# The logarithm's three rows in one transfer on ACT's queue instead of three on SP's

## The diff under test

One transfer moves the three rows, issued by ACT after its own copy has ended, where SP issued one for each row. The semaphore lse_landed counts 16 for an octet in place of 48. The timetable has the step on ACT with a cost of 0.75 and a lag of 2.0, and its paces and shifts have other values, so the order of steps on all engines changes.

```diff
-        FIRST, PACE_A, FIRST_F, PACE_F, AHEAD = 24.3, (15.0, 25.2), 76.0, 9.72, 23.6
+        FIRST, PACE_A, FIRST_F, PACE_F, AHEAD = 24.3, (17.0, 25.2), 76.0, 9.72, 23.4
...
-  SHIFT: down_t=19, share=10, down_o=14, log=19, att=-6, t0=-2, weigh=4, s1=-14, top=3, exp1=1
+  SHIFT: down_t=23, share=2, down_o=16, log=27, att=-10, t0=-10, weigh=12, s1=-22, top=5, exp1=3, lset=-2, pickWT=-8
...
-                step("sp", "lrow", s, k, cost=1.6, aim=aim, after=[("lcopy", s, k)])
+                step("act", "lrow", s, k, cost=0.75, aim=aim, after=[("lcopy", s, k)], lag=2.0)
...
-                elif kind == "lrow":
-                    s, k = key
-                    need("lse_evac", octet(s, k))
-                    for i in range(3):
-                        sp.dma_start(QA[R_NORM + i:R_NORM + i + 1, s % 2, k * HK:(k + 1) * HK, :].rearrange("o h (i q) -> o (h i) q", q=P),
-                                     lse_t[i * LC:(i + 1) * LC, :]).then_inc(sem["lse_landed"], 16)
...
-                    need("lse_landed", 48 * (octet(s, k) - 1))
+                    need("lse_landed", 16 * (octet(s, k) - 1))
                     nc.scalar.copy(lse_t[:], bank_of("lset", s, k).bitcast(BF16)[0:3 * LC, 0:P]).then_inc(sem["lse_evac"], 1)
+                elif kind == "lrow":
+                    s, k = key
+                    need("lse_evac", octet(s, k))
+                    act.dma_start(QA[R_NORM:R_NORM + 3, s % 2, k * HK:(k + 1) * HK, :], lse_t[:]).then_inc(sem["lse_landed"], 16)
...
-                    need("lse_landed", 48 * octet(s, i * 2 // N2[u]))
+                    need("lse_landed", 16 * octet(s, i * 2 // N2[u]))
```

More of the change, by code:

```diff
@@ L176, in timetable @@
     def timetable():
-        FIRST, PACE_A, FIRST_F, PACE_F, AHEAD = 24.3, (15.0, 25.2), 76.0, 9.72, 23.6
-        SHIFT = dict(down_t=19, share=10, p2=-4, h1T=7, down_o=14, lse=-6, hi=-4, xhat2=-1, max=-1, pickT=5, h2=1, lora0=1, u=12, lcopy=-2, log=19, v=4, v_sb=-4, x1=-1, pick=-1, gw1=2, split=16, um1=2, lora1=4, qk=-2, exp2=-9, g1=-2, t1=-4, att=-6, t0=-2, weigh=4, s1=-14, lrow=-16, mask=-4, floor=1, logit=-1, regroup=-2, write=8, gw0=4, top=3, exp1=1, xhat1=4)
+        FIRST, PACE_A, FIRST_F, PACE_F, AHEAD = 24.3, (17.0, 25.2), 76.0, 9.72, 23.4
+        SHIFT = dict(down_t=23, share=2, p2=-4, h1T=7, down_o=16, lse=-6, hi=-4, xhat2=-1, max=-1, pickT=5, h2=1, lora0=1, u=12, lcopy=-2, log=27, v=4, v_sb=-4, x1=-1, pick=-1, gw1=2, split=16, um1=2, lora1=4, qk=-2, exp2=-9, g1=-2, t1=-4, att=-10, t0=-10, weigh=12, s1=-22, lrow=-16, mask=-4, floor=1, logit=-1, regroup=-2, write=8, gw0=4, top=5, exp1=3, xhat1=4, lset=-2, pickWT=-8)
         t = Timetable(8, SHIFT)
```

## The computation

```python
scores = jnp.einsum('bhqd,bhkd->bhqk', q, k) * SCALE
scores = scores + rel[None, None] * alibi_slopes[None, :, None, None]
scores = jnp.where(causal_mask[None, None], -jnp.inf, scores)
attn = jnp.maximum(jax.nn.softmax(scores, axis=-1), 1e-10)
attended = jnp.einsum('bhqk,bhkd->bhqd', attn, v)
```

## The kernel as it stood

| | before |
|---|---|
| time, median of 3 (lowest to highest) | 557.37 us (554.91 to 557.46) |
| the profiled execution | 558.21 us, span 556.4 us |
| PE busy | 505.6 us, 91% |
| PEld busy | 381.1 us, 68% |
| DVE busy | 409.6 us, 74% |
| ACT busy | 309.7 us, 56% |
| POOL busy | 283.5 us, 51% |
| chain that ended last | PE 51%, DVE 23%, ACT 7%, SPq 6%, issue 5%, POOL 3%, DMA 3%, ACTq 1% |

### One profiled run, no edit

How to read it: one execution, slowest core, us unless ns; L and a number is a source line. 1 busy time by engine, 2 the same in 40 slices (tenths; PEclk the granted TensorE clock), 3 DMA queues, 4 the chain that set the end, 5 groups by cost and what they waited for, 6 DMA issues and landing times.

```text
span 556.4 us, 10465 instructions
## 1 busy us (share of the span) xinstructions
PE 505.6 (91%) x3376; PEld 381.1 (68%) x3376; DVE 409.6 (74%) x1317; ACT 309.7 (56%) x936; POOL 283.5 (51%) x548
## 2 busy tenths in 40 slices
PE   3885678989989998999999899998999999999996
PEld 2652236757767686777777677775786788788884
DVE  6649577986688798878978995898978554745443
ACT  2139796438557677783786578576686612212110
POOL 8528351644456555465754446665545534434442
PEclk9987576979989999999999899999999999999999
DMA  8786530220021002113000130220000000000000
GB/s 245 150 100 111 192 109 2 59 57 1 25 66 27 21 3 75 39 26 92 21 3 0 47 90 3 58 60 1 20 3 2 2 0 20 1 20 0 2 19 20
DMA packets 39095, 24.91 MB, mean 45 GB/s; under 512 B 6272, under 2 KB 37760, under 8 KB 39040
## 3 DMA queue, kind: packets, MB, share of 16 engines
q1 hardware_dynamic: 35872, 21.30, 15.0%
q0 software_dynamic: 1440, 2.16, 1.5%
q10 hardware_dynamic: 1728, 0.79, 1.3%
HBM read 9.22 MB, written 2.10 MB: 20 GB/s over the span
## 4 chain that ended last, share of the span: by engine, by line
PE 51%; DVE 23%; ACT 7%; SPq 6%; issue 5%; POOL 3%; DMA 3%; ACTq 1%; POOLq 0%; DVEq 0%
PE ps L1179 9%; PE ps L1192 9%; PE ps L1102 6%; PE ps L1212 5%; DVE ps L875 5%; PE ps L1081 4%; PE ps L1204 3%; PE ps L1036 3%; PE ps L1205 3%; ACT prob L710 3%; ACT ps L688 2%; SPq L456 2%; PE ps L1124 2%; SPq L503 2%; PE ps L1063 2%
## 5 line engine op out<-in xcount | busy, mean ns | idle before, releaser
L688 ACT ACTIVATE ps<-ps,shift 128x256 f32<-128x256 f32 (+3 forms) x256 | 128.9, 512 | 44.8 <-DVE shift L875 44.0
L875 DVE CUSTOM_DVE_ANT_0 ps<-ps,masks 128x256 f32<-128x256 f32 (+3 forms) x256 | 119.3, 514 | 14.5 <-PE ps L1065 12.2
L710 ACT ACTIVATE prob<-ps 128x512 f32<-128x512 f32 x160 | 83.9, 626 | 13.3 <-PE ps L1081 13.3
L1192 PE MATMUL ps<-um,b 128*128 128x256 f32 x320 | 85.2, 390 | 3.3 <-DVE act L960 3.1
L1179 PE MATMUL ps<-h2T,w 128*128 128x256 f32 x352 | 85.1, 383 | 0.2 <-ACT ps L688 0.2
L633 POOL TENSOR_TENSOR gsum<-act,pickWT 128x256 f32<-128x256 f32 (+1 forms) x48 | 38.0, 792 | 90.8 <-DVE act L960 90.3
L948 DVE SCALAR_TENSOR_TENSOR sil<-sil,ps 128x256 f32<-128x256 f32 (+1 forms) x96 | 39.8, 416 | 55.2 <-ACT sil L765 30.8
L1179 PEld LDWEIGHTS ps<-h2T,w 128*128 128x128 f32 x352 | 64.4, 190 | 10.8 <-issue 1.4
L885 DVE TENSOR_SCALAR prob<-prob 128x1536 f32<-128x1536 f32 (+1 forms) x48 | 52.6, 1107 | 24.9 <-POOL prob L607 16.8
L607 POOL TENSOR_SCALAR_AFFINE_SELECT prob<-prob 128x512 f32<-128x512 f32 x64 | 45.5, 729 | 49.6 <-ACT prob L710 49.5
L1192 PEld LDWEIGHTS ps<-um,b 128*128 128x128 f32 x320 | 57.9, 192 | 13.1 <-DVE um L941 2.4
(11 more groups left out here) (150 smaller groups left out, 888.6 us busy)
## 6 DMA issues: line engine op xcount, KB each, us to landing
QA<-qk_p SPq DMA_DIRECT2D x96, 64.0 KB, 2.6
KA<-qk_p SPq DMA_DIRECT2D x84, 64.0 KB, 2.6
result<-xs SPq DMA_DIRECT2D x8, 256.0 KB, 2.1
xs<-in_x SPq DMA_DIRECT2D x1, 1536.0 KB, 8.3
w<-in_w13T SPq DMA_DIRECT2D x1, 1408.0 KB, 7.4
prob<-in_wmod POOLq DMA_DIRECT2D x1, 1024.0 KB, 10.1
KA<-qk_p ACTq DMA_DIRECT2D x12, 64.0 KB, 6.0
QA<-lse_t SPq DMA_DIRECT2D x48, 4.0 KB, 1.7
```

Source lines behind the costliest of these rows:

```text
L688: last = activation(scores, scores, ACT.Exp, scale=-1.0, bias=shift[:, s % 2, h, blk % 2:blk % 2 + 1], accum_out=zsum[:, s % 2, h, blk % 2 ...
L710: activation(prob_of(s, g)[:, at * 512:(at + 1) * 512], bank_of("p2", s, i), ACT.Exp).then_inc(sem["p2_exp"], 1)
L875: last = nc.vector.tensor_tensor_reduce(out=scores, in0=scores, in1=qmask[:, S - wide:S], scale=-1.0, scalar=3.3e38, op0=ALU.add, op1=ALU. ...
L1192: last = mm(dst[:, j * HS:(j + 1) * HS], b13[:, c0 + j * P:c0 + (j + 1) * P], um[:, s % 2, 2 * slot + j, :], start=False, stop=True, skip_ ...
```

## Expected

The prediction took TensorE's in-order stream, 91% busy with 51% of the chain, to bound the kernel. It summed 7 + 2 - 4 = 5 us of gain and expected 552 us, from 543 to 559.

## Measured

Change in run time: +1.3%.

The changed kernel took 564.22 us (median of 4, 563.92 to 564.65) beside 557.41 us of the kernel before (554.91 to 558.79). The ratio is 1.0128, with a 95% interval from 1.0091 to 1.0165: slower, by 6.8 us. Timed a second time it took 565.03 us beside 556.15, a ratio of 1.0158 (1.0113 to 1.0202). Single executions of the kernel before lie between 554.06 and 559.89 us in all its timings; the one that was profiled took 558.21 us, some 2 us over the later medians of 555.7 to 556.2, so a difference of 2 us between two profiles says little.

A forecast was written before the change was run, and what follows sets the result against it.

The forecast's parts named there:

- let the timetable stand at zero: Orders of all engines: the retuned timetable moves them, can't be priced from the profile, and only widens the range both ways.
- The waits for the rows: TensorE before the second score product: nine waits give back 1.2 us each, 10.8 us, of which 7 us count.
- 2 us for SP's earlier regroup transfers: SP's queue: without the three row issues, its regroup transfers start earlier, a gain of 2 us.
- 4 us for ACT's issues: ACT's queue: sixteen issues of 0.63 us, 10 us, delay exponentials that free TensorE's banks; 4 us of loss reach the end.
- these three terms: The sum: 7 us from row waits, plus 2 us from SP's regroup transfers, minus 4 us for ACT's issues.
- The way to the other side: ACT's issues delay exponentials and the new order opens waits late in the feed-forward part: about 561 us; slower had chance 0.14.

## Afterwards

### Why the prediction was wrong

The main cause of the measured outcome is the order of steps (with the PSUM banks that go with it) that the timetable makes once the row transfer is a step of ACT; it is not the transfer. Two kernels show it. With the old order kept and only the transfer changed, the kernel took 557.5 us beside 555.7, which is no measurable change. With the new order and the three old transfers on SP it took 571.5 us beside 555.7. The changed kernel has both and took 564.2 beside 557.4, and 565.0 beside 556.2 when timed again. In its trace TensorE's matmuls wait 19.6 us for VectorE, where they waited 11.5 before and 12.4 with the old order kept.

- **The prediction let the timetable stand at zero.** "The retuned timetable moves all engines' orders, which the profile can't price; it widens the range on both sides" is the step that failed. The term left out of the sum is the largest of all: 15.7 us with the old transfers, which fit the new order badly, and with the new transfer nearly all of the 6.8 to 8.9 us that the change lost. With the old paces and shifts and the step on ACT the kernel took 565.1 us beside 556.2, so the loss comes without the retuned numbers too. The planner fills each engine's order by the earliest possible start in its table of costs, so one step that moves can make other orders on every engine.
- **How the new order loses.** In the orders as the planner made them anew VectorE needs 418.7 to 421.6 us for the instructions that took it 409.6 before and 410.7 with the old order kept; TensorE's idle time is 56 to 65 us, against 51 us in both kernels with the old order. In one place this was isolated. At 317 to 321 us GpSimd's additions stand beside VectorE's small operations, four of which took 0.67 to 1.20 us for 0.17; TensorE then stood idle for 3.33 and 1.35 us, and its granted clock was 0.50 and 0.55 in the two stretches of five microseconds behind. By idle time and clock the place costs 9.0 us in one profile and 7.2 in another, and its counterpart in the kernel before 4.0. With GpSimd's step moved away it cost 5.4 us and the kernel took 560.9 us beside 555.8: 5.1 us over before, where the changed kernel was 6.8 and 8.9 over it. Moving VectorE's own step alone gave nothing (564.2 us). With both moved the place cost 3.5 us, no more than before, and the kernel still took 560.9 us. So some 5 us of the loss were not isolated; of VectorE's 10.3 us of growth 7.8 were still there, and its largest part, 4.2 us more in the 48 floors (the operation that keeps the probabilities at 1e-10 or more), was not looked into.
- **The waits for the rows were counted twice, and their length taken for their worth.** The prediction gave each of nine waits 1.2 us, 10.8 in all, and let 7 us reach the end. The nine are five moments, four of which are seen at the matmul and at its weight load both, and the fifth, of 0.36 us, at a weight load alone; TensorE's matmuls stood idle for the rows for 6.1 us in four waits, so 7 us were not there to be had. With the old order kept, all 6.1 us went away, and the time did not fall: the matmuls' waits for ACT grew from 15.8 to 22.0 us, and ACT's share of the chain from 7% to 12%.
- **2 us for SP's earlier regroup transfers.** The prediction added these for SP's queue being free sooner. With the old order kept, a wait of 2.1 us for key rows went away and the share of SP's queue in the chain went from 6% to 0%; nothing came of it at the end, as TensorE's whole idle time stayed at 51 us.
- **4 us for ACT's issues.** The prediction let 4 of sixteen times 0.63 us reach the end. The issue took 0.73 us, 11.7 us for sixteen in place of 10; the longest took 1.31 us. The sign was right; the matmuls' waits for ACT grew by 6.2 us, and how much of that is the issues, and how much the former wait for the rows, now ended by ACT, was not separated. With the old order kept, these three terms together gave between nothing and 0.55% of loss, where 7 + 2 - 4 = 5 us of gain were forecast. In the new order the same transfer won about 7 us, since there the matmuls' idle time that ended with the rows was 13.6 us with three transfers on SP and 4.9 us with one on ACT. What a shorter wait is worth is a property of the order in which it stands.
- **The way to the other side.** The prediction gave 561 us for ACT's issues before its exponentials together with new waits late in the kernel. New waits did open, the largest at 320 us in the middle of the kernel and one of 1.46 us in the late part, and the price was near; ACT's issues, which were named first, were not the driver. So that the price was near is in part luck.

The Trainium skill, "DMA: Bandwidth & Descriptors", section "Issuing engines are not separate DMA queues", says that issuing from another engine saves only the issuing engine's time, usually small beside the transfer. The trace differs on "small": in the changed kernel one issue on ACT took 0.72 us from 86.01 us on, and the product that waited for its rows began at 88.11, so the issue was a third of the way.

### What to carry to other kernels

Where a planner makes all engines' orders from one list of steps, a change of one step is two changes: time the step with the old order held fixed, and the new order with the old step, before either is judged. A wait that a profile lists for a weight load and for its matmul is one wait, and it is worth no more than the slack of what ends the next wait; on a critical engine that is 91% busy, look for what comes second before counting it. A hole's price in lost clock differs between executions of one kernel, so take it from more than one profile. And where an engine's busy time grows at the same count of instructions, look for what the new order has put beside it: here GpSimd's additions beside VectorE's small operations, which is 3.0 of 10.3 us.

### What the runs showed of the hardware

In the changed kernel four of VectorE's operations on two columns, 0.16 us alone, took until the end of the GpSimd operation beside them; two of them: one from 317.13 to 317.85 us beside a multiplication from 317.12 to 317.84, and one from 319.95 to 321.15 beside the second of two additions that ended at 321.12. They ended within 0.03 us of the GpSimd instruction; they were not merely slowed by a share. GpSimd is held up too: beside VectorE's split on 512 columns, moved ahead in its order, its two additions took 3.01 us, where beside the small operations they took 2.50. The maxima, which work on PSUM, took 514 ns in the mean before and 516 after. The Trainium skill, "SBUF — State Buffer", section "Who interferes with whom", says that a VectorE instruction with two SBUF inputs contends with a GpSimd instruction that reads SBUF, and that the ports which the two share are an exclusive lock, held for a whole instruction by whoever issues first. The trace agrees, with these numbers.

The clock behind a hole cost up to nearly as much as the hole, and not the same in every execution. In the changed kernel 4.83 us of idle time cost 4.2 us of clock in one profile, with stretches at 0.50 and 0.55, and 2.3 us in another, with 0.50 and 0.93; in the kernel before 2.33 us of idle time were followed by a stretch at 0.69, 1.7 us, and with the old order and the transfer on ACT 2.34 us in the same place by 1.00 and no loss; with both steps moved 2.03 us by 0.88 and 0.77, 1.5 us.

One issue of the three rows on ACT took 0.73 us in the median where ACT's issues of the key rows took 0.63 and SP's issues of one row 0.59; what makes the difference wasn't tried.
